# Dividing an elementwise subtraction between GpSimd and VectorE by columns instead of by heads

## The edit

Of the 1536 columns of a tile (three heads side by side) GpSimd makes the first 640 in every tile, in one operation, and VectorE the other 896. Head 0 and a quarter of head 1 are GpSimd's, the rest of head 1 and head 2 VectorE's. The counts of the two semaphores become one per tile. In the first and last tile of a chunk, where TensorE goes head by head, the order of the heads is 2, 0, 1 instead of 1, 2, 0, and the engines that copy the sums out follow it (VectorE takes head 0 instead of 2, ScalarE heads 2 and 1 instead of 1 and 0).

```diff
+        POOL_COLUMNS = 640
...
-        LAST_ORDER = (1, 2, 0)
+        LAST_ORDER = (2, 0, 1)
...
+        def columns(tile, m):
+            return tile[:, m % LEAD].rearrange("p h r -> p (h r)")
...
-        def heads_of_pool(m):
-            return (0, 1) if m % 2 else (0,)
-
-        def heads_of_vector(m):
-            return (2,) if m % 2 else (1, 2)
...
                 pool.wait_ge(high_ready, m + 1)
                 if m >= LEAD:
                     pool.wait_ge(gathered_part, m - LEAD + 1)
-                for h in heads_of_pool(m):
-                    nc.gpsimd.tensor_tensor(weighted_low[:, m % LEAD, h], weighted[:, m % LEAD, h],
-                                            weighted_high[:, m % LEAD, h].bitcast(F32), ALU.subtract) \
-                      .then_inc(pool_low_ready, 1)
+                nc.gpsimd.tensor_tensor(columns(weighted_low, m)[:, 0:POOL_COLUMNS],
+                                        columns(weighted, m)[:, 0:POOL_COLUMNS],
+                                        columns(weighted_high, m)[:, 0:POOL_COLUMNS].bitcast(F32),
+                                        ALU.subtract).then_inc(pool_low_ready, 1)
...
                 dve.wait_ge(high_ready, m + 1)
                 if m >= LEAD:
                     dve.wait_ge(gathered_part, m - LEAD + 1)
-                heads = slice(heads_of_vector(m)[0], HEADS)
-                nc.vector.tensor_tensor(weighted_low[:, m % LEAD, heads], weighted[:, m % LEAD, heads],
-                                        weighted_high[:, m % LEAD, heads].bitcast(F32), ALU.subtract) \
-                  .then_inc(low_ready, len(heads_of_vector(m)))
+                nc.vector.tensor_tensor(columns(weighted_low, m)[:, POOL_COLUMNS:],
+                                        columns(weighted, m)[:, POOL_COLUMNS:],
+                                        columns(weighted_high, m)[:, POOL_COLUMNS:].bitcast(F32),
+                                        ALU.subtract).then_inc(low_ready, 1)
...
-                    pe.wait_ge(low_ready, vector_lows(m + 1))
-                    for h in heads_of_vector(m):
-                        product(h, x_high, weighted_low, False, True)
-                    pe.wait_ge(pool_low_ready, pool_lows(m + 1))
-                    for h in heads_of_pool(m):
+                    pe.wait_ge(low_ready, m + 1)
+                    pe.wait_ge(pool_low_ready, m + 1)
+                    for h in range(HEADS):
                         last = product(h, x_high, weighted_low, False, True)
```

More of the change, by code:

```diff
@@ L804, in high_part @@
                     act.wait_ge(high_used, m - LEAD + 1)
-                    act.wait_ge(low_ready, vector_lows(m - LEAD + 1))
-                    act.wait_ge(pool_low_ready, pool_lows(m - LEAD + 1))
+                    act.wait_ge(low_ready, m - LEAD + 1)
+                    act.wait_ge(pool_low_ready, m - LEAD + 1)
                 nc.scalar.copy(weighted_high[:, m % LEAD], weighted[:, m % LEAD]).then_inc(high_ready, 1)
@@ L869, in _ @@
                     if t == 1 and c:
-                        take_head(c - 1, 1)
+                        take_head(c - 1, 2)
                     high_part(m)
                     if t == 1 and c:
-                        take_head(c - 1, 0)
+                        take_head(c - 1, 1)
                     i = m // PAIR + AHEAD
@@ L884, in _ @@
                         choose(c + 1)
+                take_head(CHUNKS - 1, 2)
                 take_head(CHUNKS - 1, 1)
-                take_head(CHUNKS - 1, 0)
                 store(CHUNKS - 1)
@@ L975, in weigh @@
                     dve.wait_ge(high_ready, m - LEAD + 1)
-                    dve.wait_ge(pool_low_ready, pool_lows(m - LEAD + 1))
-                    dve.wait_ge(low_ready, vector_lows(m - LEAD + 1))
+                    dve.wait_ge(pool_low_ready, m - LEAD + 1)
+                    dve.wait_ge(low_ready, m - LEAD + 1)
                 dve.wait_ge(looked, m + 1)
@@ L1052, in _ @@
                     if t == 1 and c:
-                        take_head(c - 1, 2)
+                        take_head(c - 1, 0)
                     if t in (5, 7, 9) and c:
@@ L1061, in _ @@
                 low_parts(CHUNKS * TILES - 1)
-                take_head(CHUNKS - 1, 2)
+                take_head(CHUNKS - 1, 0)
                 for h in range(HEADS):
@@ L1162, in gather @@
                             last.then_inc(high_used, 1)
-                            pe.wait_ge(pool_low_ready, pool_lows(m + 1))
-                        elif h in heads_of_pool(m):
-                            pe.wait_ge(pool_low_ready, pool_lows(m) + h + 1)
-                        else:
-                            pe.wait_ge(low_ready, vector_lows(m + 1))
+                        pe.wait_ge(low_ready, m + 1)
+                        if h < HEADS - 1:
+                            pe.wait_ge(pool_low_ready, m + 1)
                         last = product(h, x_high, weighted_low, False, True)
```

## The computation

```python
def _gat_head(h, node_adj, edge_adj, W, a):
    hW = h @ W
    hp = (node_adj > 0).astype(hW.dtype) @ hW
    hm = (node_adj < 0).astype(hW.dtype) @ hW
    e_plus = jax.nn.leaky_relu(jnp.concatenate([hp, hm], axis=1) @ a, ALPHA)[:, 0]
    e_minus = jax.nn.leaky_relu(jnp.concatenate([hm, hp], axis=1) @ a, ALPHA)[:, 0]
    att = jnp.where(edge_adj > 0, e_plus[None, :], NEG_INF)
    att = jnp.where(edge_adj < 0, e_minus[None, :], att)
    att = jax.nn.softmax(att, axis=1)
    return att * edge_adj @ hW
...
edge_support = (head 0 + head 1 + head 2) / HEADS
```

## Baseline

| what | before |
|---|---|
| median of 3 runs | 1587.07 us (1581.97 to 1587.08) |
| profiled execution, its own time | 1587.7 us |
| its span | 1585.9 us |
| PE busy in the span | 1369.5 us (86%) |
| DVE busy | 1341.6 us (85%) |
| ACT busy | 1106.9 us (70%) |
| POOL busy | 599.1 us (38%) |
| first and last start of the weighing (L979) | 355.3 and 1220.1 us |
| PE idle ahead of its looks (L1140), 768 of them | 75.6 us |
| DVE busy from 460 to 960 us, per 100 us | 91.8 to 93.3 us |
| granted TensorE clock there | 0.98 to 1.00 |

### Its profile

The page is one execution under the profiler, slowest core; times in us unless marked ns, Lnnn a source line. Parts: engine busy times, 40 slices in busy tenths (PEclk is TensorE's granted clock), DMA queues, the critical chain, the costliest instruction groups (busy, mean ns, idle before and its releaser), DMA issues. The chain is left out here.

```text
span 1585.9 us, 19060 instructions
## 1 busy us (share of the span) xinstructions
PE 1369.5 (86%) x6272; PEld 941.7 (59%) x6272; DVE 1341.6 (85%) x1235; ACT 1106.9 (70%) x1058; POOL 599.1 (38%) x468
## 2 busy tenths in 40 slices
PE   6999999359989999899899899898988388489997
PEld 5655555226656666566566566665655266368786
DVE  4888888549999999998999999999998178987886
ACT  5988999177777777777777777777655165666674
POOL 0000000015557557557566566566665033120000
PEclk9999999769999999999999999999999599699999
DMA  7877777454545545455455455453221534389894
GB/s 284 278 274 263 279 271 258 119 230 145 160 146 159 165 148 159 154 160 157 155 158 161 154 159 166 151 162 120 80 87 54 160 98 148 109 298 353 324 379 179
DMA packets 71891, 295.93 MB, mean 187 GB/s; under 512 B 8812, under 2 KB 14444, under 8 KB 53916
## 3 DMA queue, kind: packets, MB, share of 16 engines
q1 hardware_dynamic: 68108, 288.41, 54.1%
q10 hardware_dynamic: 3696, 6.46, 1.1%
HBM read 288.38 MB, written 6.46 MB: 186 GB/s over the span
## 5 line engine op out<-in xcount | busy, mean ns | idle before, releaser
L702 POOL TENSOR_TENSOR p_weighted_low<-p_weighted,p_weighted_high 128x512 fp32r<-128x512 f32 x384 | 497.1, 1310 | 350.0 <-ACT p_weighted_high L807 350.0
L807 ACT CAST p_weighted_high<-p_weighted 128x1536 fp32r<-128x1536 f32 x256 | 378.5, 1479 | 223.3 <-DVE p_weighted L979 216.4
L979 DVE TENSOR_TENSOR p_weighted<-p_ps_look,p_adj_t 128x1536 f32<-128x1536 f32 x256 | 449.5, 1756 | 60.9 <-DVE p_weighted_low L988 38.3
L988 DVE TENSOR_TENSOR p_weighted_low<-p_weighted,p_weighted_high 128x1024 fp32r<-128x1024 f32 (+1 forms) x256 | 355.5, 1389 | 0.4 <-ACT p_weighted_high L807 0.4
L1151 PE MATMUL p_ps_gathered<-p_weighted_high,x_high 128*128 128x512 f32 x768 | 246.1, 422 | 0.1
L1151 PE MATMUL p_ps_gathered<-p_weighted_low,x_high 128*128 128x512 f32 x768 | 228.1, 398 | 2.5 <-POOL p_weighted_low L702 2.0
L1151 PE MATMUL p_ps_gathered<-p_weighted_high,x_low 128*128 128x512 f32 x768 | 229.2, 400 | 0.0
L1140 PE MATMUL p_ps_look<-p_chosen,p_table 32*128 32x512 f32 x768 | 129.3, 497 | 75.6 <-DVE p_weighted L979 74.7
L322 DVE TENSOR_TENSOR p_low<-p_adj_t,p_high 128x2048 fp32r<-128x2048 f32 x64 | 146.3, 2286 | 34.5 <-PE p_ps_masks L405 31.9
L1151 PEld LDWEIGHTS p_ps_gathered<-p_weighted_high,x_high 128*128 128x128 f32 x768 | 135.3, 190 | 62.7 <-issue 35.2
L1151 PEld LDWEIGHTS p_ps_gathered<-p_weighted_low,x_high 128*128 128x128 f32 x768 | 145.7, 190 | 40.4 <-POOL p_weighted_low L702 2.9
(11 more groups left out here) (147 smaller groups left out, 1825.8 us busy)
## 6 DMA issues: line engine op xcount, KB each, us to landing
p_adj_t<-in_adj_c SPq DMA_DIRECT2D x138, 1024.0 KB, 5.3
p_stage<-in_adj SPq DMA_DIRECT2D x128, 512.0 KB, 3.9
p_adj_t<-in_adj_c SPq DMA_DIRECT2D x108, 512.0 KB, 3.6
p_diag<-in_diag_row ACTq DMA_DIRECT2D x8, 256.0 KB, 4.0
p_x_cols<-in_x_cols SPq DMA_DIRECT2D x1, 2048.0 KB, 8.0
neighbour_sums<-p_sums ACTq DMA_DIRECT2D x8, 256.0 KB, 4.0
edge_support<-p_support_t ACTq DMA_DIRECT2D x8, 256.0 KB, 2.2
p_inputs<-neighbour_sums SPq DMA_DIRECT2D x8, 256.0 KB, 2.9
```

Of the source, the lines that this page charges most:

```text
L702: nc.gpsimd.tensor_tensor(weighted_low[:, m % LEAD, h], weighted[:, m % LEAD, h], weighted_high[:, m % LEAD, h].bitcast(F32), ALU.subtract) \
L807: nc.scalar.copy(weighted_high[:, m % LEAD], weighted[:, m % LEAD]).then_inc(high_ready, 1)
L979: nc.vector.tensor_tensor(weighted[:, m % LEAD], ps_look[:], adj_t[:, i % ADJ, k].unsqueeze(1).broadcast_to([P, HEADS, CHUNK]), ALU.mult). ...
L988: nc.vector.tensor_tensor(weighted_low[:, m % LEAD, heads], weighted[:, m % LEAD, heads], weighted_high[:, m % LEAD, heads].bitcast(F32), ...
```

## Timing with the edit

The kernel now needs 3.3% less time.

The changed kernel took 1531.93 us (median of 4 runs, 1530.76 to 1538.18) against 1587.07 us: a ratio of 0.9671, 95% interval 0.9652 to 0.9691, 55 us faster. A fourth execution of the kernel before took 7192.85 us and is not in its median; nothing on record says why. The profiled spans are 1585.9 and 1531.2 us. The loop over 256 tiles, from the first to the last start of VectorE's weighing, went from 864.8 us (355.3 to 1220.1) to 814.5 us (352.8 to 1167.3), 50.3 of the 54.7 us between the spans.

What follows compares the result with a forecast made beforehand. VectorE was taken to set the attention loop's pace, with TensorE close to co-critical; 0.28 us less per tile, 71 us over 256, less some 17 us of that gain, gave 1533 us, between 1516 and 1556.

Steps and rivals of the forecast that it cites:

- VectorE sets the pace, and it stands for GpSimd rather than sharing with it: Attention loop: VectorE has little idle time, and its subtraction seems to stand until GpSimd is done, ending 0.55 us later.
- An even division lets the step settle near 3.05 us: Attention loop: GpSimd ends at 3.27 us, a step without wait is 2.99 us; they settle at about 3.05 us.
- GpSimd's 640 columns take 1.60 us: GpSimd's subtraction in each tile: 640 columns should take about 1.60 us, against 2.56 us for 1024.
- 0.28 us less for each of 256 tiles, 71 us: Attention loop: the mean step falls from 3.33 to about 3.05 us, 0.28 us less per tile, 71 us over 256.
- took off some 17 us: Attention loop: some 17 us of gain lost, as TensorE's looks are delayed and VectorE's extra operations at chunk borders stay.
- The way to slower: Attention loop: all steps become 3.53 us, 0.2 us more per tile, for 1638 us; slower by over 0.5% had chance 0.04.

## Looking back

### Why the prediction was right

The main cause of the gain: before the change VectorE's subtractions stood about 111 us for GpSimd, and after it about 30 us. Alone, the subtraction takes 0.69 us for 512 columns (its mean when GpSimd's operations were cut to 16 columns), 1.08 us for 896 and 1.22 us for 1024 (their common values where no GpSimd operation meets them). So the work itself was 128 x (0.69 + 1.22) = 244.5 us before and 256 x 1.08 = 276.5 us after, while the trace has 355.5 and 307.0 us. VectorE got 32 us more work and 80.5 us less standing time; the difference, 48.5 us, is nearly the 50.3 us by which the loop over the tiles became shorter.

In the following, a step is the time from one VectorE subtraction to the next, and a plain step is one in which VectorE only weighs and subtracts.

*VectorE sets the pace, and it stands for GpSimd rather than sharing with it.* Right. After GpSimd's end VectorE needed 0.55 us for 512 columns, 0.83 us for 768 and 0.95 us for 896, about 1.07 ns per column each time: nothing of its columns had been done before. This holds over the whole trace of the changed kernel: the 58 subtractions that no GpSimd operation overlapped took 1.07 to 1.08 us, and the 109 that started at least 0.2 us before the end of a GpSimd subtraction all ended 0.94 to 0.96 us after that end. The weighing, which reads one input from PSUM, took 1756 ns on average before and after, and also with GpSimd's operations cut to 16 columns. The Trainium skill says in "SBUF — State Buffer", section "Who interferes with whom", that a VectorE instruction with two SBUF inputs and a GpSimd instruction that reads SBUF block each other, the later one until the earlier has ended, and that a VectorE instruction with at most one SBUF input, outside the two-port modes, doesn't contend with GpSimd; these numbers agree with both.

*An even division lets the step settle near 3.05 us.* Right: plain steps of 3.04 to 3.06 us in the trace, where the two kinds of step had been 3.12 and 3.53 us. The division in turns lost because a GpSimd operation that ends early gives nothing back and one that ends late costs nearly its whole excess. With GpSimd's mean share of 768 columns left as it was, but the same in every tile, the kernel took 1538.8 us against 1584.6 us for the kernel before on that chip. So the even division, with the single operation per tile and the order of the products that came with it, brought 46 us, and the smaller share of 640 columns the rest, some 4 to 7 us (the intervals of the two overlap; the loop was 9 us longer with 768). With 512 columns on GpSimd it took 1547.5 us, and with 512 and 768 in turns, whose mean is 640, 1541.4 us.

*GpSimd's 640 columns take 1.60 us.* It was 1.58 us on average. The runs have 1.30, 1.58 and 1.85 us for plain operations of 512, 640 and 768 columns, so 2.15 ns for each further column, with some 0.2 us beside it. The Trainium skill gives 4497 ns for a two-input addition of 2048 columns on GpSimd ("GPSIMD Engine Reference", "Elementwise — side-by-side cycle accounting"), 2.2 ns a column, close to the measured rate; by it 640 columns would be an estimated 1.41 us.

*The forecast reckoned 0.28 us less for each of 256 tiles, 71 us, and took off some 17 us because TensorE comes close to setting the pace as well.* The size was right, the reason only in part, and that the total came out within about 1 us is in part luck. The loop fell by 50.3 us, so about 21 us of the 71 went missing in it. TensorE did come close: it was busy 484.2 of the 500 us from 460 to 960 us, against 462.8 us before. But VectorE's waits for a look rose only from 6.5 to 14.3 us, and 10.0 us of waits for GpSimd's low part at eight places went away, so its whole idle time ahead of the weighing fell a little, from 60.9 to 59.3 us. The main part lies in the subtraction itself. Before, work that came between, such as copies at chunk borders, used up part of the odd tile's wait: at 1.22 and 1.65 us the plain steps' subtractions would add up to 367 us, and the trace has 355.5 us, 12 us less. After, at 1.13 to 1.19 us each, some 296 us, the trace has 307.0 us, 11 us more. Among the longest after are those that meet GpSimd while it also adds heads or clears a diagonal: six that met its addition of two heads stood 5.2 us together. The other 4.4 us of the gain lie outside the loop, were not forecast and weren't traced to a cause; the loop's first start alone varies from 352.8 to 357.8 us over the six traces.

*The way to slower: every subtraction now meets a running GpSimd operation, so all steps become like the slow ones at 3.53 us.* The meeting came about, in 185 of 256 tiles, but not the cost: VectorE starts only 0.23 us (median) before GpSimd's end, where it had been 1.11 us in the slow step.

### What to carry to other kernels

Where two engines divide work and one stands until the other's operation has ended, look in the trace at when the second one arrives, and size the first one's operation to end just then; the mean share is the wrong measure, since an operation that ends too early gives nothing back for one that ends too late. A busy engine may be standing: compare the same instruction's time per column in places where the other engine is idle. When the wait is gone, look at what comes next: with GpSimd's operations cut to 16 columns in the kernel before, VectorE's waits for TensorE's look rose from 6.5 to 47.7 us, and the loop gained only 80 us of the 108 us that VectorE's subtractions became shorter.

### What the runs showed of the hardware that was not expected

With the same work in every tile (768 columns on each engine), the wait did not settle but alternated: VectorE's subtraction took 0.95 and 1.5 us in turn, the steps 2.83 and 3.41 us, around the mean of 3.12 us. A long step lets the next GpSimd operation end nearly in time, and a short one doesn't, so a disturbance is handed on unchanged.

A short wait cost nothing. In one of the short steps GpSimd ended 0.11 us after VectorE's subtraction had started (843.28 + 1.85 = 845.13 us against 845.02 us), and the subtraction still took 0.95 us, as it did alone:

```profile
843.28 1.85 POOL L692 TENSOR_TENSOR p_weighted_low<-p_weighted,p_weighted_high 128x768 fp32r<-128x768 f32 x1 [0.98 <-ACT p_weighted_high L798]
845.02 0.95 DVE L978 TENSOR_TENSOR p_weighted_low<-p_weighted,p_weighted_high 128x768 fp32r<-128x768 f32 x1
```

The same shows in 896 columns, which took 1.08 us alone and ended 0.95 us after GpSimd: some 0.13 us of the operation passes while it stands, so the wait of 0.23 us in the changed kernel costs only about 0.10 us.

GpSimd seems to stand for VectorE as well. Two multiplications of 128 x 128 that clear a diagonal met a subtraction of the changed kernel:

```profile
821.05 1.58 POOL L692 TENSOR_TENSOR p_weighted_low<-p_weighted,p_weighted_high 128x640 fp32r<-128x640 f32 x1 [1.29 <-ACT p_weighted_high L798]
...
822.58 1.73 POOL L685 TENSOR_TENSOR p_adj_t<-p_adj_t,p_off_diag 128x128 f32<-128x128 f32 x2
822.62 1.37 DVE L978 TENSOR_TENSOR p_weighted_low<-p_weighted,p_weighted_high 128x896 fp32r<-128x896 f32 x1
```

VectorE's subtraction ended at 823.99 us and GpSimd's pair at 824.31 us, 0.32 us later. It fits that VectorE got in between the two multiplications and the second stood for it; the trace shows the pair as one row, so this isn't shown directly. Over the run such a multiplication took 856 ns on average, against 559 ns in the run where GpSimd's subtractions were cut to 16 columns and VectorE's followed another pattern.
